# Rebuilding the back half of a fused MetaFormer layer: centred residual and gate logits straight from the first norm and the raw input, and a hand-ordered last unit

## The chip, the cores and the metric

One core of one Trainium2 chip runs the kernel. The metric is device microseconds of a whole execution; the median of several runs is given, and one execution was profiled. The engines are named as in the profile: PE (matrix engine), DVE (vector engine), ACT (scalar engine), POOL (GpSimd), SP (the queue that issues most transfers).

## The reference, cut to what matters

The input `x` has 4 images of 1024 tokens with 64 channels. All arithmetic is fp32.

```
xn  = layernorm(layernorm_c(x)) * g + b                 # front
u   = silu(causal_conv4(xn @ Wx) + cb);  z = xn @ Wz
B, C, dt = split(u @ x_proj);  delta = softplus(dt @ Wdt + b)
h_t = exp(delta_t * A) * h_(t-1) + delta_t * u_t * B_t  # 16 states, scan over 1024 tokens
y   = ((sum_n h*C + u*D) * silu(z)) @ out_proj + skip * xn
x1  = x + layernorm(y) @ proj + proj_b                  # "the residual"
t   = layernorm(x1);  logits = t @ gate_w + gate_b      # route to 1 of 8 experts, capacity 640
out = x1 + prob * expert(t)                             # relu(t @ w1 + b1) @ w2 + b2
```

A token past the capacity of its expert gets only `x1`. A token's place in its expert is its rank, counted over all earlier tokens.

## The kernel before, in words

Tokens are worked on in tiles of 128; an image has T = 8 tiles. The work is cut into V = 5 units: images 0, 1 and 2 whole, then image 3 as six tiles (`CARRY`, unit 3) and two tiles (unit 4, the last). The last unit is never scattered to experts: all eight experts are computed for its 256 tokens ("dense"), and the right one is picked with a one-hot part of the activations.

Every engine has a program of its own, written out by hand and kept in step by semaphores, and every engine works in order. The loops run over units `v` and 16 steps `n` (the 16 states). In step `n` of unit `v` there are:

* `decay` on ACT: `dA = exp(delta*A_n)`, three buffers;
* `drive` (L1079) and `scan` (L1100) on DVE: `Bp = Cp*B_n`, then the scan over the unit's tokens. In unit 4 `drive_pair` (L1086) does two states in one instruction;
* the product `h*C_n` on POOL (L444), four buffers, and its sum into `Yp` on PE (`add_state`, L841);
* slices of `front(v+1, n)`, which prepares the next image, and of `back(v-1, n)`, which finishes the unit before.

`bring_B` and `bring_C` on SP bring each state's row, broadcast over 128 partitions, into four slots each.

`back(v, n)` before the change, by step: 0 gate `yt = Yp*sz` (DVE L1114); 1 mixer output in M0 (PE L852, L857); 2 square and copy `y2` (ACT L613, L615), sum over channels (DVE L1117); 3 inverse root, then one scaled copy for each tile into `n2` (ACT L622; in the last unit one DVE instruction, L1120); 4 to 6 transposes, copies to `bT`, product with `PW` (PE L872, semaphore b_pr); 7 residual = product + x into `rows` (DVE L1127, semaphore b_t1); 8 and 9 the residual is transposed and copied to `bT` (L881, L631); 10 and 11 times the centring matrix `cen` (PE L889), squared and copied (ACT L636, L637, semaphore b_cg); 12 logits (PE L896) and sum of squares (DVE L1131); 13 inverse root, scaled rows (ACT L646), logits scaled, maximum (DVE L1136 to L1141); 14 one-hot choice (DVE L1145 to L1150, semaphore b_oh); 15 ranks (PE L902 to L910, semaphore b_pos) and slot numbers (DVE L1159 to L1176, semaphore b_idx).

POOL then scatters each tile's rows to the experts' slots in DRAM (`scatter`, L483), one indirect transfer a tile. Those of unit `v` are issued in unit `v+2`; those of `CARRY` after the last unit. When they have landed SP loads each expert's 640 rows (L376), and the expert stage runs: `turn` (L982), `up` (L993), `down` (L1003) on PE, ReLU on ACT (L745, L747), an epilogue of nine DVE instructions for each expert, and five indirect stores to `out` by POOL for each (L512). PE starts the expert stage with `turn(0)`, behind all of `back(V-1, n)` up to step 12. The first expert's `down` follows the third chunk's `up`.

## Time and profile before

| what | value |
|---|---|
| median of 3 runs (lowest, highest) | 412.36 us (411.41, 413.70) |
| the profiled execution's own time | 411.15 us |
| its span | 409.4 us |
| busy, of the span | PE 322.9, DVE 317.7, POOL 270.5, ACT 227.7 us |
| unit 0 to 3, from the first `drive` of each | about 65, 69, 70 and 50 us |
| unit 4 and its back | 287 to 334 us |
| expert stage | 334 us to the end |

The span is the time that the profile covers on the core; the execution's own time has 1.75 us more around it. In the rows below, a line has start and duration in us, the engine, the line of the kernel, the operation, what it writes and reads, how many instructions were merged, and in square brackets how long the engine had been idle before and what ended it. Matmuls in fp32 are recorded as two passes, so a product for one tile gives two records.

### The profile page before, as it was taken

The page shows a single profiled execution, that of the slowest core. Times are in us where ns is not written, and L with a number is a line of the kernel's source. Part 1 is how long each engine was busy: PE and PEld are TensorE (multiplying, and loading weights), DVE is VectorE, ACT ScalarE, POOL GpSimd, SP SyncE. Part 2 cuts the span into 40 slices and gives each one's busy share as a digit, 9 for nine tenths or more (in the row PEclk, how much of TensorE's full clock was granted, in tenths as well). Part 3 has the DMA queues.
Part 4 walks back from the last instruction along what each step waited for, and adds up shares of the span by engine and source line. Part 5 has one row for each costly group of instructions (what it writes and reads, how often), then busy time and mean ns, then how long its engine had stood idle before and what let it go on. Part 6 is the DMA issues. An engine that isn't in the chain of part 4 may idle for free. (4 is left out here: it accounts for less than half of the span.)

```text
span 409.4 us, 4291 instructions
## 1 busy us (share of the span) xinstructions
PE 322.9 (79%) x1257; PEld 189.2 (46%) x1257; DVE 317.7 (78%) x358; ACT 227.7 (56%) x405; POOL 270.5 (66%) x204
## 2 busy tenths in 40 slices
PE   7823979667988799897979996995987659999920
PEld 3311423123634344542535553552754437989920
DVE  4899997999997979999896899999475423666740
ACT  5456687618676955679685736454165126464410
POOL 3526837988564788789597689765683520677772
PEclk9965898978899978989975799899587558999975
DMA  5187999999879767888885468993467063000000
GB/s 103 28 291 259 272 262 393 371 286 352 281 275 287 241 198 256 233 282 290 290 278 178 150 190 254 287 284 99 92 132 140 14 178 88 10 12 17 24 11 0
DMA packets 44370, 78.68 MB, mean 192 GB/s; under 512 B 16434, under 2 KB 26477, under 8 KB 44346
## 3 DMA queue, kind: packets, MB, share of 16 engines
q1 hardware_dynamic: 41450, 73.88, 58.7%
q0 software_dynamic: 2896, 4.53, 3.9%
q8 instruction: 10, 0.16, 0.2%
q14 instruction: 14, 0.11, 0.1%
HBM read 72.30 MB, written 7.54 MB: 195 GB/s over the span
## 5 line engine op out<-in xcount | busy, mean ns | idle before, releaser
L444 POOL TENSOR_TENSOR prod<-h,csb 128x1024 f32<-128x1024 f32 (+2 forms) x80 | 153.6, 1922 | 65.8 <-DVE h L1100 36.0
L841 PE MATMUL Yp<-prod,ident 128*128 128x512 f32 (+1 forms) x288 | 145.5, 637 | 18.5 <-POOL prod L444 18.5
L1100 DVE TENSOR_TENSOR_SCAN h<-dA,Bp 128x1024 f32<-128x1024 f32 (+1 forms) x64 | 137.7, 2152 | 4.8 <-ACT hl L602 1.4
L597 ACT ACTIVATE dA<-delta,aneg 128x1024 f32<-128x1024 f32 (+2 forms) x80 | 76.8, 972 | 41.2 <-DVE h L1100 36.8
L841 PEld LDWEIGHTS Yp<-prod,ident 128*128 128x128 f32 x288 | 58.0, 218 | 82.3 <-issue 47.7
L1079 DVE TENSOR_TENSOR Bp<-Cp,bsb 128x1024 f32<-128x1024 f32 (+1 forms) x64 | 74.6, 1166 | 5.3 <-DMA bsb<-bc_rows 3.2
L512 POOL DMA_INDIRECT out_dram<-dA,h x20 | 20.3, 1016 | 24.9 <-DVE dA L1267 19.1
L483 POOL DMA_INDIRECT slots<-rows_,slot x30 | 30.2, 1008 | 6.6 <-issue 4.7
L993 PE MATMUL Cp<-prod,w1s 128*128 128x384 f32 (+1 forms) x64 | 22.0, 469 | 0.0
L1003 PEld LDWEIGHTS Bp<-w2s,prod 128*128 128x128 f32 x160 | 18.9, 192 | 0.3
L1003 PE MATMUL Bp<-w2s,prod 128*128 128x64 f32 x160 | 18.9, 273 | 0.0
L512 POOL DMA_INDIRECT out_dram<-dA,csb x15 | 15.2, 1012 | 4.6 <-issue 4.3
L737 ACT ACTIVATE prod<-Bp 64x384 f32<-64x384 f32 (+1 forms) x16 | 6.9, 429 | 17.7 <-PE Bp L982 17.1
L889 PE MATMUL M<-cen,bT 64*128 64x64 f32 x64 | 11.6, 334 | 5.1 <-ACT bT L631 4.9
L889 PEld LDWEIGHTS M<-cen,bT 64*128 64x128 f32 x64 | 10.7, 244 | 10.4 <-ACT bT L631 7.4
L1253 DVE TENSOR_TENSOR dA<-Bp,b2s 128x320 f32<-128x320 f32 x8 | 3.9, 492 | 14.9 <-PE Bp L1003 14.9
L837 PE MATMUL Yp<-u,diagD 128*128 128x512 f32 (+1 forms) x18 | 13.0, 861 | 2.4 <-ACT xnT L533 2.4
L993 PEld LDWEIGHTS Cp<-prod,w1s 128*128 128x128 f32 x64 | 12.0, 208 | 3.2 <-issue 0.6
L1100 DVE TENSOR_TENSOR_SCAN h<-dA,hl,Bp 128x256 f32<-128x256 f32 x16 | 11.5, 737 | 1.3 <-DVE Bp L1086 0.4
L812 PE MATMUL M<-u,bcT 128*128 128x512 f32 x12 | 6.8, 645 | 6.8 <-ACT u L543 3.6
L591 ACT ACTIVATE Cp<-te 128x1024 f32<-128x1024 f32 x3 | 3.1, 1028 | 16.1 <-DVE Bp L1079 16.1
L793 PE MATMUL M<-ident,fz 128*64 128x128 f32 x24 | 4.0, 321 | 9.9 <-issue 8.9
(251 smaller groups left out, 532.1 us busy)
## 6 DMA issues: line engine op xcount, KB each, us to landing
bsb<-bc_rows SPq DMA_DIRECT2D x48, 512.0 KB, 5.4
csb<-bc_rows SPq DMA_DIRECT2D x48, 512.0 KB, 5.5
bsb<-bc_rows SPq DMA_DIRECT2D x16, 384.0 KB, 4.8
csb<-bc_rows SPq DMA_DIRECT2D x16, 384.0 KB, 4.6
slots<-fill POOLq DMA_DIRECT2D x1, 2600.0 KB, 22.3
bsb<-bc_rows SPq DMA_DIRECT2D x16, 128.0 KB, 3.8
csb<-bc_rows SPq DMA_DIRECT2D x16, 128.0 KB, 4.1
h<-slots SPq DMA_DIRECT2D x4, 325.0 KB, 5.1
```

The costliest lines, as they stand in the source:

```text
L444: po.tensor_tensor(prod[:, k % 4, c], h[:, k % 3, c], csb[:, k % CSLOTS, c], ALU.mult).then_inc(s_pP, 1)
L483: po.indirect_dma_start(slots_dram[:, :], bass.IndirectOffsetOnAxis(ap=slot[:, v % 2, t:t + 1], axis=0), rows(v)[:, t, :], None, bounds_ch ...
L512: po.indirect_dma_start(out_rows, bass.IndirectOffsetOnAxis(ap=xe[e][:, k, R_ID:R_ID + 1].bitcast(I32), axis=0), yo[:, e % 2, k, :], None, ...
L597: ac.activation(dA[:, k % 3, c], at(delta, UNITS[v][0])[:, c], ACT.Exp, scale=aneg[:, n:n + 1]).then_inc(s_dA, 1)
L737: ac.activation(xT[0:C, e % 2, k0 * P:k1 * P], Bp[0:C, 0:(k1 - k0) * P], ACT.Copy).then_inc(e_xT, 1)
L837: te_.matmul(Yp[:, c], diagD[:, :], u[:, b % 2, c], start=True, stop=False, skip_group_check=True)
L841: ins = te_.matmul(Yp[:, c], idn, prod[:, k % 4, c], start=False, stop=(n == 15), skip_group_check=True)
L889: ins = te_.matmul(M1[:, t * C:(t + 1) * C], bT[0:C, (4 * q + t) * P:(4 * q + t + 1) * P], cen[:, :], start=True, stop=True)
L993: te_.matmul(Cp[:, k * HALF:k * HALF + (k1 - k0) * P], w1s[:, e, k * P:(k + 1) * P], xT[:, e % 2, k0 * P:k1 * P], start=True, stop=True).t ...
L1003: ins = te_.matmul(Bp[:, HALF + k * C:HALF + (k + 1) * C], part[:, e % 2, k * P:(k + 1) * P], w2s[:, e, i, :], start=(i == 0), stop=(i == 1))
L1079: ve.tensor_tensor(Bp[:, span(v)], Cp[:, span(v)], bsb[:, k % CSLOTS, span(v)], ALU.mult).then_inc(s_mul, 1)
L1100: ve.tensor_tensor_scan(h[:, k % 3, c], dA[:, k % 3, c], Bp[:, c] if whole(v) else Bp[:, n % 2 * HALF:n % 2 * HALF + LW], hl[:, n:n + 1] i ...
```

## The change: what it does

* **Back.** The normalised mixer output `n2` is made by one DVE instruction in all units, straight from PSUM; `y2` is gone. Both sums of squares come from ACT's accumulator: one Square for each tile with `accum_out` in place of one wide Square and a DVE reduction.
* The centred residual and the logits are one product with 72 columns: `x` transposed (`xrT`) times `cgw = [cen | cen@gate]` plus `bT` times `PWc = PW@cgw`. The residual itself is computed after it (step 9 on PE, step 10 on DVE), is not transposed any more, and nothing on the way to the logits reads it. The raw `x` is transposed on PE in steps 13 and 14 of its own unit (`x_turn`) and copied by ACT in steps 14 and 15 (`x_columns`).
* The steps of `back` move: product 6 and 8, squares 7 and 9, root 10, logits copy and scaling 11, choice 12, ranks 13, slots 14. The second half of the convolution goes from step 3 to 4 on PE and from 4 to 5 on ACT, and on PE it waits for `n2` (b_n2).
* `PWT` and `PWc` cost one more round between PE and ACT before unit 0's steps.
* **Last unit.** The loops run over four units. The last one is an order written by hand: 4 instructions that drive four states each, 16 scans, 8 POOL products of two states in place, 8 pairs of sums on PE, with the parts of `back(CARRY, .)` set between them. Its B and C rows come as 8 transfers of four states into buffers that are free by then; four of the eight are issued within `CARRY`.
* **Expert stage.** The experts' rows no longer use the buffer of `h`. `back(LAST, 13)` comes ahead of `turn(0)`. `down(0)` comes right behind `up(1)`.

```diff
@@ scalar: front, back
-                if n in (3, 4):
-                    q = n - 3
+                if n in (3, 5):
+                    q = n // 2 - 1
...
-                    ac.activation(sq[:, 0:nt, :], tiles(M0[:, 0:nt * C], C, nt), ACT.Square).then_inc(b_sq, 1)
-                    if not last(v):
-                        ac.activation(y2[:, 0:nt, :], tiles(M0[:, 0:nt * C], C, nt), ACT.Copy).then_inc(b_y2, 1)
+                    for t in range(nt):
+                        ins = ac.activation(sq[:, t, :], mixer_bank(v)[:, t * C:(t + 1) * C], ACT.Square,
+                                            accum_out=bs[:, 0, t:t + 1])
+                    ins.then_inc(b_sq, 1)
...
-                    if not last(v):
-                        act.drain()
-                        for t in range(nt):
-                            ins = ac.activation(n2[:, t, 0:C], y2[:, t, :], ACT.Copy, scale=bs[:, 2, t:t + 1])
-                        ins.then_inc(b_n2, 1)
...
+                if n in (7, 9) and quad(v, (n - 7) // 2):
+                    q, m = (n - 7) // 2, quad(v, (n - 7) // 2)
                     act.wait_ge(b_lg, quads(v) + q + 1)
-                    src = tiles(M1[:, 0:m * C], C, m)
-                    ac.activation(sq[:, 4 * q:4 * q + m, :], src, ACT.Square)
+                    src = tiles(turn_bank(v, q)[:, 0:m * (C + E)], C + E, m)
+                    for t in range(m):
+                        ac.activation(sq[:, 4 * q + t, :], src[:, t, 0:C], ACT.Square, accum_out=bs[:, 10, 4 * q + t:4 * q + t + 1])
                     ac.activation(cg[:, 4 * q:4 * q + m, :], src, ACT.Copy).then_inc(b_cg, 1)
@@ tensor: back
+                if n in (6, 8) and quad(v, n // 2 - 3):
+                    q, m = n // 2 - 3, quad(v, n // 2 - 3)
+                    pe.wait_ge(b_n2T, quads(v + 1) if v < CARRY else quads(v) + q + 1)
+                    if q == 1 and v < CARRY:
+                        pe.wait_ge(b_cg, quads(v) + 1)
+                    for t in range(m):
+                        tok, dst = (4 * q + t) * P, turn_bank(v, q)[:, t * (C + E):(t + 1) * (C + E)]
+                        te_.matmul(dst, xrT[:, t0 * P + tok:t0 * P + tok + P], cgw[:, :], start=(t == 0), stop=False,
+                                   skip_group_check=True)
+                        ins = te_.matmul(dst, bT[:, tok:tok + P], PWc[:, :], start=False, stop=(t == m - 1),
+                                         skip_group_check=True)
+                    ins.then_inc(b_lg, 1)
+                if n == 9:
+                    pe.wait_ge(b_cg, quads(v + 1))
                     for t in range(nt):
-                        ins = te_.matmul(M1[:, t * C:(t + 1) * C], bT[:, t * P:(t + 1) * P], PW[:, :], start=True, stop=True)
+                        ins = te_.matmul(proj_bank(v)[:, t * C:(t + 1) * C], bT[:, t * P:(t + 1) * P], PW[:, :], start=True, stop=True)
                     ins.then_inc(b_pr, 1)
@@ vector: back
-                if n == 2:
-                    dve.wait_ge(b_sq, v + 1)
-                    ve.reduce_sum(bs[:, 0, 0:nt], sq[:, 0:nt, :], X).then_inc(b_var, 1)
-                if n == 3 and last(v):
+                if n == 3:
                     dve.wait_ge(b_rs, v + 1)
...
-                if n == 7:
+                if n == 10:
                     dve.wait_ge(b_pr, v + 1)
...
-                if n == 12:
-                    dve.wait_ge(b_cg, quads(v + 1))
-                    ve.reduce_sum(bs[:, 10, 0:nt], sq[:, 0:nt, :], X).then_inc(b_var3, 1)
@@ vector: the last unit
+            drive_four(0)
+            scan_last(0)
+            scan_last(1)
+            back(CARRY, 0)
+            scan_last(2)
+            scan_last(3)
+            drive_four(1)
+            scan_last(4)
+            scan_last(5)
+            scan_last(6)
+            back(CARRY, 3)
+            scan_last(7)
+            drive_four(2)
+            for n in range(8, 12):
+                scan_last(n)
+            drive_four(3)
+            scan_last(12)
+            scan_last(13)
+            back(CARRY, 11)
+            scan_last(14)
+            back(CARRY, 12)
+            scan_last(15)
+            back(CARRY, 10)
+            back(CARRY, 14)
+            for n in (0, 3, 10, 11, 12, 14):
+                back(LAST, n)
@@ scalar: the last unit
+            for n in range(8):
+                decay_last(n)
+            carry(N - 1)
+            for n in range(8, 12):
+                decay_last(n)
+            back(CARRY, 2)
+            back(CARRY, 3)
+            for n in range(12, N):
+                decay_last(n)
+            for n in (5, 6, 7, 9, 10, 11, 12, 13):
+                back(CARRY, n)
@@ gpsimd: the last unit
+            back(CARRY, 13)
+            for p in range(N // 2):
+                products(p)
+                if p < 7:
+                    scatter(CARRY - 1, p + 1, p + 2)
...
+            back(LAST, 13)
+            scatter(CARRY, 0, UNITS[CARRY][2])
@@ tensor: the last unit
+            add_state(CARRY, 15)
+            back(CARRY, 1)
+            add_pair(0)
+            add_pair(1)
+            back(CARRY, 4)
+            back(CARRY, 5)
+            add_pair(2)
+            back(CARRY, 6)
+            back(CARRY, 8)
+            add_pair(3)
+            add_pair(4)
+            back(CARRY, 9)
+            add_pair(5)
+            back(CARRY, 13)
+            add_pair(6)
+            add_pair(7)
+            for n in (1, 4, 6, 9, 13):
+                back(LAST, n)
@@ tensor: expert stage
-                if i >= 2 and i % 2 == 0:
+                if i == 1:
+                    down(0)
+                if i >= 4 and i % 2 == 0:
                     down(i // 2 - 1)
```

## Rows read from the trace of the kernel before

**Rows 1.** Windows: unit 1, and unit 4 beside the back of `CARRY`.

```profile
97.20:166.50 69.30, 60.92 (x211) 31.68 (x210) 62.77 (x53) 48.55 (x75) 48.11 (x23) 0.90 0.79 258
...
287.00:321.00 34.00, 27.96 (x123) 19.44 (x124) 21.51 (x43) 13.96 (x41) 20.53 (x27) 0.70 0.56 110
```

**Rows 2.** Timeline of DVE in units 1 and 2: one step, then the waits.

```profile
109.44 2.28 DVE L1100 TENSOR_TENSOR_SCAN h<-dA,Bp 128x1024 f32<-128x1024 f32 x1
111.75 1.23 DVE L1079 TENSOR_TENSOR Bp<-Cp,bsb 128x1024 f32<-128x1024 f32 x1
...
129.94 0.69 DVE L1127 TENSOR_TENSOR rows_<-M,xs_in 128x512 f32<-128x512 f32 x1 [2.38 <-PE M L872]
...
151.06 0.69 DVE L1131 TENSOR_REDUCE bs<-sq 128x8 f32<-128x512 f32 x1 [2.39 <-ACT cg L637]
...
197.84 0.69 DVE L1127 TENSOR_TENSOR rows_<-M,xs_in 128x512 f32<-128x512 f32 x1 [1.01 <-PE M L872]
...
219.93 0.69 DVE L1131 TENSOR_REDUCE bs<-sq 128x8 f32<-128x512 f32 x1 [3.36 <-ACT cg L637]
...
226.87 0.23 DVE L1136 TENSOR_TENSOR M<-M,bs 128x64 f32<-128x64 f32 x1 [1.61 <-ACT bs L607]
```

**Rows 3.** Timeline of ACT in units 1 and 2.

```profile
105.88 0.60 ACT L613 ACTIVATE sq<-M 128x512 f32<-128x512 f32 x1 [0.66 <-PE M L857]
...
110.22 2.02 ACT L622 ACTIVATE n<-y,bs 128x64 f32<-128x64 f32 x8
...
140.56 1.13 ACT L576 ACTIVATE small<-ex,edge 128x1024 uint8<-128x1024 f32 x1
...
208.46 1.13 ACT L576 ACTIVATE small<-ex,edge 128x1024 uint8<-128x1024 f32 x1
```

**Rows 4.** Timeline of ACT: narrow instructions.

```profile
31.00 0.20 ACT L705 ACTIVATE woT<-M 128x64 f32<-128x64 f32 x1
31.10 0.16 ACT L706 ACTIVATE ggw<-M 64x8 f32<-64x8 f32 x1
...
282.23 0.20 ACT L602 ACTIVATE hl<-h 128x1 f32<-128x1 f32 x1 [1.40 <-DVE h L1100]
```

**Rows 5.** Timeline of PE: products for 8 tiles, and for 6 tiles.

```profile
128.01 1.90 PE L872 MATMUL M<-PW,bT 65*128 65x64 f32 x16
...
293.17 2.82 PE L857 MATMUL M<-woT,yt 128*128 128x64 f32 x12
```

**Rows 6.** Timeline of DVE in unit 4 and behind it.

```profile
286.95 0.70 DVE L1086 TENSOR_TENSOR Bp<-Cp,bsb 128x512 f32<-128x512 f32 x1
...
290.52 0.96 DVE L1114 TENSOR_TENSOR yt<-Yp,sz 128x768 f32<-128x768 f32 x1 [1.89 <-PE Yp L841]
...
301.13 1.39 DVE L1100 TENSOR_TENSOR_SCAN h<-dA,hl,Bp 128x256 f32<-128x256 f32 x2 [0.20 <-ACT dA L597]
...
320.75 0.16 DVE L1176 TENSOR_TENSOR slot<-M,bs 128x6 int32<-128x6 f32 x1
321.77 0.42 DVE L1114 TENSOR_TENSOR yt<-Yp,sz 128x256 f32<-128x256 f32 x1 [0.85 <-PE Yp L841]
...
333.16 0.23 DVE L1150 TENSOR_TENSOR oh<-M,bs 128x16 bf16<-128x16 f32 x1
```

**Rows 7.** The chain that ended last, between unit 4 and the experts.

```profile
321.67 1.01 POOL slots L483
...
330.34 3.19 DMA h<-slots
```

**Rows 8.** Timeline of POOL in the expert stage: first and last of 40.

```profile
349.68 1.00 POOL L512 DMA_INDIRECT out_dram<-dA,h  x1 [19.07 <-DVE dA L1267]
...
400.96 0.97 POOL L512 DMA_INDIRECT out_dram<-dA,bsb  x1 [0.31 <-issue]
```

**Rows 9.** Timeline of ACT and PE around the first `down`.

```profile
340.54 0.47 ACT L747 ACTIVATE prod<-Cp,b1c 128x256 f32<-128x256 f32 x1
...
342.20 2.42 PE L1003 MATMUL Bp<-w2s,prod 128*128 128x64 f32 x20
```

More of the change, by code:

```diff
@@ L487, in _ @@
             last_slot = po.to_reg(E * CAP - 1)
-            for v in range(V):
+            for v in range(LAST):
                 for n in range(16):
@@ L496, in _ @@
                     scan(v, n)
+                    if v == CARRY and n == 15:
+                        scatter(CARRY - 1, 0, 1)
                     if v == 0 and n == 1:
@@ L654, in back @@
                                   bias=float(E * CAP)).then_inc(b_base, 1)
+                if n == 13 and not last(v):
+                    act.drain()
+                    if v >= 2:
+                        act.wait_ge(b_sent, sent(v - 1))
+                    for t in range(nt):
+                        ins = ac.activation(rows(v)[:, t, 0:C], cg[:, t, 0:C], ACT.Copy, scale=bs[:, 12, t:t + 1])
+                    ins.then_inc(b_h3, 1)
             act_set()
@@ L755, in dense_hidden @@
                               bias=b1c[:, j:j + 1]).then_inc(d_hid, 1)
-            for n in range(15):
-                back(V - 1, n)
+            for n in (2, 3, 5, 7, 10, 11, 12):
+                back(LAST, n)
             channels(0)
```

324 lines of the change are left out of this document (187 added, 137 removed).

## Prediction, made before the changed kernel was run

> **What bounds the kernel now.** I read the stages' windows first, then the timeline of each engine in each stage, then the chain that ended last. Three stretches have three different limits.
>
> Units 0 to 3 are bound by DVE. A step is one scan and one drive; from one scan to the next it takes 3.64 us [rows 2], sixteen make 58 us of a unit's 69, and DVE is busy 62.8 of unit 1's 69.3 us [rows 1]. What DVE adds for the back is paid in full, and so is each wait. There are five waits for the back's results: 2.38 and 2.39 us in unit 1, 1.01, 3.36 and 1.61 us in unit 2 [rows 2], together 10.75 us. ACT and PE have idle time there, but they work in order, so what counts is when a result comes.
>
> Unit 4 is bound by the chain of the back of `CARRY`. From the first drive at 286.95 to the last slot number at 320.9 it takes 34.0 us [rows 6], while DVE is busy only 21.5 of 34 us [rows 1]. The granted clock is 0.70 there, so PE spends part of it at its lower level: 12 records for 6 tiles take 2.82 us, against 16 for 8 tiles in 1.90 us in unit 1 [rows 5]. Behind the slots come six scatters, from 321.67 on, and the load of the first expert, 330.34 to 333.53 [rows 7].
>
> The expert stage looks PE-bound in the busy shares, but its end is POOL's. The first of the 40 stores of results starts at 349.68 and the last at 400.96 [rows 8], a mean pitch of 1.315 us, and the idle time between any two is 0.30 us with no engine awaited. So the end hangs on when the first expert's result is ready; work saved on PE later in the stage gains nothing until some 4 us are used up (the eighth expert's stores begin at 395.8, about 4 us after its data).
>
> **Units 1 to 3.** DVE loses two reductions a unit and gains one multiplication of the same 128x512 size. Such an instruction takes 0.69 us [rows 2] and moves the next one by 0.6, so the net is 0.6 us a unit, 1.8 us in all. The waits are another matter. The residual, which was in step 7, is in step 10, and PE now computes its product only when ACT has written both halves of `cg`. The second half is ACT's work of step 9, behind four long instructions of the front whose last ends at 140.56 + 1.13 = 141.7 in unit 1 and at 209.6 in unit 2 [rows 3].
>
> What is added on ACT is a Square for each tile with an accumulator output, which the trace doesn't show. Let p be its pitch. The lower bound is 0.10 us, the distance of two narrow copies from PSUM (31.00 to 31.10); the upper one is 0.20 + 0.20 = 0.40 us, such a copy and a one-column instruction behind it that overlap in nothing [rows 4]. Eight scaled copies of this shape ran at 0.25 [rows 3]. [...]
>
> The Trainium skill, "ScalarE: Activation LUTs", section "What ACT_TABLE_LOAD costs", gives 186 ns + 0.833 ns a column with immediate operands and an overlap of about 93 ns; "VectorE: DVE Perf Modes", section "Two Vector instructions with no wait between them", says of a VectorE op with an accumulator output that it is two instructions. The first agrees with the narrow copies ahead (0.20 us, starts 0.10 apart). If ScalarE does the second too, the estimate from these pages is 239 - 93 + 93 = 239 ns a tile, and the sum below would end 2.2 us earlier.
>
> The mixer's output was ready for ACT at 105.9 [rows 3]. Eight squares (2.8 us), a decay and the roots (about 1.8 us) end near 110.5, and DVE comes for them at the end of step 3, about 112.4: no wait there, and it stays so up to p = 0.59. In its place, the second half of the convolution comes a step later on PE, which delays the Silu and the front behind it by some 0.6 us; one `bT` copy fewer on ACT gives back 0.5. So I move the end of the long instructions by 0.2: to 141.9 and 209.8.
>
> Then come 4p + 0.35 = 1.75 us for the squares and the copy, and 2.0 us for the product (1.90 [rows 5] and a handover): b_pr at 145.65 and 213.55. DVE comes for it three steps after the place where it waited before: 129.94 - 2.38 + 3 x 3.64 = 138.5 in unit 1, and 196.83 + 10.9 = 207.75 in unit 2. The waits are 7.15 and 5.8 us, together 12.95 against 10.75: **2.2 us lost**. Steps 11 to 14 should have none: the logits' copy waits for the residual (one PSUM bank), but DVE has a whole step of 3.6 us between the two, and ranks and slots come from DVE itself. Behind PE's wait in step 9 are the sums of the products; POOL may be three products ahead of them, DVE three scans ahead of POOL, and the wait of PE (some 6 us, under two steps) stays inside that. Unit 3 has no front, ACT is free, and the wait is none. So units 1 to 3 come to -1.8 + 2.2 = **+0.4 us**.
>
> Costed at nothing: `x_turn` and `x_columns` (8 transposes, 2 copies a unit, in place of the residual's transposes), beside the scans; were ACT the limit they would cost 1.1 us a unit. The round for `PWc` (about 0.3 us) delays unit 1's front, which ends far ahead of DVE. The four transfers of 512 KB in `CARRY` join a window at about 225 GB/s, where unit 1 has 258 [rows 1]; should they delay a row, each costs at most 1.7 us. On SP they stand ahead of the C and B rows, which are issued some four steps ahead of use.
>
> **Unit 4.** I count from the first drive, D. The sum of `CARRY`'s last state ends at D+3.5 as before (the gating then starts at 290.52 [rows 6]); PE's two products for six tiles take 2.8 us each at this clock [rows 5], so the mixer output is there at D+9.0, as before. From here: squares 6p = 2.1 (11.2 with a handover); root 0.65 (11.85); `n2` on DVE 0.55 (12.45), which three scans behind the second drive have waited for; transposes 1.1 and the two `bT` copies, behind four decays on ACT (14.6); the sums of one pair and the 72-column products, 24 records at the mid of the two rows, 3.3 (17.6); squares and copies of the second half 2p + 0.27, with the first half's 4p + 0.35 beside the products (19.3); root 0.65, copy of the logits 0.2 (20.2). DVE has the four drives (1.23 each) and the scans (0.65 to 0.7 each, [rows 6]) up to state 13 done at 19.4, so it waits 0.8; scaling 1.1 (21.3), a scan, choice 0.85 (22.85), a scan, residual 0.55 (24.05), slots 1.4 (**25.5**). PE's ranks need 0.9 and are done at 23.8. POOL's products and its scatters of unit 2 take 2.6 us for a pair, and the last product ends at 24.8. Against 34.0 that is **8.5 us less**. The gain is the residual's leg (product, sum, transpose, copy, 4 to 5 us of handovers), two reductions, and the waits for single rows of B.
>
> The six scatters and the first load behind them stay, so the first expert can start at 333.8 - 8.5, D+38.3. The other input of that start is the last unit's own back. It ran from 321.77 to 333.39, 11.6 us [rows 6]; from the new gating at D+25.6 it would end at 37.2 even if nothing in it were shorter, and 0.5 for the ranks that PE now does ahead of `turn(0)` makes 37.7. So the scatters still decide, by 0.6 us or more.
>
> **Expert stage.** `down(0)` started at 342.20 to 342.35, behind the third chunk's products. Its operands were there at 340.54 + 0.47 = 341.0 [rows 9]. Placed ahead it starts there: **1.3 us less** until POOL's first store. PE idles about 0.6 us for it, within the 4 us that it has.
>
> **Sum.** +0.4 - 8.5 - 1.3 = -9.4 us. The profiled execution took 411.15 us (span 409.4 and 1.75 around), so 401.75; the median of the runs is 1.2 above that execution, so **403.0 us**.
>
> **Rivals.** (a) *As summed*, 403.0; its own range 400.5 to 406. Chance 0.5.
>
> (b) *The accumulated Square is cheap*, p = 0.25 as the scaled copies or less. Twenty tiles of it lie on the path (four in each of units 1 and 2, twelve in unit 4): 20 x 0.10 = 2.0 us, 401.0; at p = 0.10 it is 5.0 us, 398. For it: the narrow copies overlap by half. Against: no copy has to give a sum. Chance 0.15.
>
> (c) *The wait moves and grows*. PE stands in step 9 for ACT, and the front's products and the sums stand behind it; if the front of the next image comes later by a step, ACT's long instructions come later too, and the wait in step 10 is 3.6 us longer in units 1 and 2 each. 403.0 + 7.2 = 410.2. If only one unit suffers, 406.6. For it: ACT and PE already wait for each other in steps 9 to 12 of these units. Against: DVE waits in neither before step 10. Chance 0.2.
>
> (d) *The last unit's back decides the start of the experts*, since all of it, ranks too, stands ahead of `turn(0)`. At the low clock its narrow products may take twice as long, 2 us on 37.7, which gives D+39.7, 1.4 us later: 404.4. Chance 0.07.
>
> (e) *Slower.* One mechanism: the Square with accumulator as the price of a tile, on ACT, in every back. Above p = 0.59 DVE waits in step 3 as well, with 8 tiles a unit. At p = 0.9: 8 x 0.31 in three units, 4 x 0.55 in two, 12 x 0.55 in unit 4, 7.4 + 4.4 + 6.6 = 18.4 us, 421.4. It decides from about p = 0.72 on, where 20 x 0.37 + 24 x 0.13 = 10.5 has eaten the gain. That is far above the 0.40 bound. Chance 0.05.
>
> (f) *The change does little*: the hand order of unit 4 makes DVE wait for ACT or PE about as long as before, for instance because four decays and all squares stand in one queue; a chain of 31 us in place of 25.5 leaves 3.9 us of the gain, 408.5. Chance 0.03.
>
> **The numbers.** The predicted time is (a). Down to 398.5 the range takes in most of (b), up to 409.5 most of (c) and (d). A difference of 0.5% (2.1 us) is about what a measurement of this kernel tells from none: faster means under 410.3, slower over 414.4. From (a), (b), (d), (f) and most of (c): faster 0.86; same, (c) when both units suffer in full or a little more, 0.08; slower, (e) and a worse (c), 0.06.
>
> **What would show it.** In the profile after: DVE's waits in units 1 and 2 should be one each, in front of the residual in step 10, released by PE's product, 6 to 7 us long; none in front of `n2`. Squares of 128x64 should repeat every 0.35 us with whatever reads the sum. In unit 4, the last slot number 25.5 us behind the first drive of four, and the first scatter 0.7 us later. The first store of results 8.5 + 1.3 us earlier from the first drive on, and from there 40 at 1.315 us. I am wrong if DVE waits in step 3 or in steps 11 to 14, if the sum is read out more slowly than 0.2 us, if the first load of an expert's rows lands and PE isn't there, or if POOL's stores get gaps.

## The result, and the profile after

| what | before | after |
|---|---|---|
| median (lowest to highest), 10 runs each | 412.25 us (411.06 to 415.72) | 423.29 us (419.51 to 425.03) |
| the profiled execution's own time | 411.15 us | 423.27 us |
| its span | 409.4 us | 421.6 us |
| DVE busy | 317.7 us | 313.9 us |

The ratio is 1.0252, with the 95% interval [1.0215, 1.0290]: the change makes the kernel slower by 2.5%, and 423.3 lies far above the forecast of 403.0 and above its range. Medians here are of all runs and ratios are of the fast runs alone, so that a ratio is not always the quotient of two medians. DVE was relieved as planned (3.8 us less busy), so what it gained was more than lost in waits.

First the clearest rows, those of DVE in units 1 to 3 (one at least stands for each kind of wait of over 0.6 us). They answer to [rows 2]:

```profile
101.39 1.23 DVE L1249 TENSOR_TENSOR yt<-Yp,sz 128x1024 f32<-128x1024 f32 x1 [1.13 <-PE Yp L947]
...
113.27 0.68 DVE L1252 TENSOR_TENSOR n<-M,bs 128x512 f32<-128x512 f32 x1
...
136.88 2.29 DVE L1238 TENSOR_TENSOR_SCAN h<-dA,Bp 128x1024 f32<-128x1024 f32 x1 [1.25 <-ACT dA L666]
...
150.62 0.69 DVE L1259 TENSOR_TENSOR rows_<-M,xs_in 128x512 f32<-128x512 f32 x1 [10.18 <-PE M L992]
...
155.45 0.23 DVE L1265 TENSOR_TENSOR M<-M,bs 128x64 f32<-128x64 f32 x1 [0.68 <-ACT M L717]
...
228.30 0.69 DVE L1259 TENSOR_TENSOR rows_<-M,xs_in 128x512 f32<-128x512 f32 x1 [11.46 <-PE M L992]
233.54 0.23 DVE L1265 TENSOR_TENSOR M<-M,bs 128x64 f32<-128x64 f32 x1 [1.09 <-ACT M L717]
239.73 0.44 DVE L1281 TENSOR_TENSOR oh<-M,bs 128x64 bf16<-128x64 f32 x1 [1.20 <-POOL earlier L516]
...
258.40 1.23 DVE L1249 TENSOR_TENSOR yt<-Yp,sz 128x1024 f32<-128x1024 f32 x1 [2.46 <-PE Yp L947]
```

The residual (L1259, step 10) waits 10.18 us in unit 1 and 11.46 us in unit 2, each time for PE's product L992. In step 3 (L1252, which writes `n2`) there is no wait. Before, the five waits of these units came to 10.75 us [rows 2]; these two alone make 21.64.

The last unit and the way to the first expert, on DVE and POOL, against [rows 6 and 8]:

```profile
306.46 1.23 DVE L1214 TENSOR_TENSOR Bp<-Cp,trel 128x1024 f32<-128x1024 f32 x1
...
326.53 0.22 DVE L1265 TENSOR_TENSOR M<-M,bs 128x48 f32<-128x48 f32 x1 [2.90 <-ACT M L717]
...
334.30 0.16 DVE L1306 TENSOR_TENSOR slot<-M,bs 128x6 int32<-128x6 f32 x1
335.22 1.01 POOL L531 DMA_INDIRECT slots<-rows_,slot  x1 [1.52 <-DVE slot L1306]
...
360.96 0.97 POOL L576 DMA_INDIRECT out_dram<-dA,csb  x1 [18.36 <-DVE dA L1417]
368.23 0.97 POOL L576 DMA_INDIRECT out_dram<-dA,csb  x1 [1.02 <-DVE dA L1417]
...
413.06 0.97 POOL L576 DMA_INDIRECT out_dram<-dA,bsb  x1 [0.30 <-issue]
```

From such landmarks the 12.2 us of span can be placed:

| stretch, us | before | after | difference | predicted |
|---|---|---|---|---|
| start to the first drive of the last unit | 286.95 | 306.46 | **+19.5** | +0.4 |
| that drive to the last slot number | 34.0 | 28.0 | -6.0 | -8.5 |
| last slot number to the first store of results | 28.8 | 26.5 | -2.3 | -1.3 |
| first store to the end of the span | 59.7 | 60.6 | +0.9 | 0 |

So the last unit and the expert stage gave 7.3 us of the 9.8 that were forecast, and units 0 to 3 lost 19.5 us. The starts of the units (L1249) divide that: 0.8 before unit 1's back, 8.3 in unit 1, 9.9 in unit 2, 0.5 in unit 3, where no front is beside the back.

### The profile page after: what moved, and what is told of

The parts are those of the page before. It is cut to its first block and busy times, and to the rows that moved or that the text cites. A ratio compares the mean times of both kernels' runs of the same rounds, so it can differ in the third digit from the quotient of the medians.

```text
span 421.6 us, 4312 instructions
## 1 busy us (share of the span) xinstructions
PE 327.4 (78%) x1263; PEld 192.0 (46%) x1263; DVE 313.9 (74%) x348; ACT 227.8 (54%) x491; POOL 270.6 (64%) x197
## 5 line engine op out<-in xcount | busy, mean ns | idle before, releaser
L492 POOL TENSOR_TENSOR prod<-h,csb 128x1024 f32<-128x1024 f32 (+1 forms) x64 | 142.1, 2221 | 66.2 <-DVE h L1238 34.9
L947 PE MATMUL Yp<-prod,ident 128*128 128x512 f32 (+1 forms) x256 | 131.5, 647 | 22.8 <-POOL prod L492 22.8
L947 PEld LDWEIGHTS Yp<-prod,ident 128*128 128x128 f32 x256 | 50.9, 213 | 85.4 <-issue 48.8
L666 ACT ACTIVATE dA<-delta,aneg 128x1024 f32<-128x1024 f32 (+1 forms) x64 | 69.1, 1092 | 33.5 <-DVE h L1238 31.2
L576 POOL DMA_INDIRECT out_dram<-dA,csb x30 | 30.7, 1023 | 27.9 <-DVE dA L1417 20.6
L1259 DVE TENSOR_TENSOR rows_<-M,xs_in 128x512 f32<-128x512 f32 (+1 forms) x4 | 2.6, 656 | 23.2 <-PE M L992 23.2
L992 PE MATMUL M<-PW,bT 65*128 65x64 f32 x60 | 12.0, 382 | 6.8 <-ACT cg L708 6.8
L992 PEld LDWEIGHTS M<-PW,bT 65*128 65x128 f32 x60 | 11.6, 294 | 9.0 <-ACT cg L708 8.8
L984 PE MATMUL M<-cgw,xrT 64*128 64x72 f32 x60 | 14.1, 318 | 1.0 <-ACT bT L701 1.0
L986 PE MATMUL M<-PWc,bT 65*128 65x72 f32 x60 | 14.3, 323 | 0.0
L984 PEld LDWEIGHTS M<-cgw,xrT 64*128 64x128 f32 x60 | 9.5, 198 | 6.9 <-issue 3.7
## 6 DMA issues: line engine op xcount, KB each, us to landing
slots<-fill POOLq DMA_DIRECT2D x1, 2600.0 KB, 23.4
bcs<-bc_rows SPq DMA_DIRECT2D x2, 512.0 KB, 12.2
```

Source lines behind the costliest of these rows:

```text
L492: po.tensor_tensor(prod[:, k % 4, c], h[:, k % 3, c], csb[:, k % CSLOTS, c], ALU.mult).then_inc(s_pP, 1)
L576: po.indirect_dma_start(out_rows, bass.IndirectOffsetOnAxis(ap=xe[e][:, k, R_ID:R_ID + 1].bitcast(I32), axis=0), yo[:, e % 2, k, :], None, ...
L666: ac.activation(dA[:, k % 3, c], at(delta, UNITS[v][0])[:, c], ACT.Exp, scale=aneg[:, n:n + 1]).then_inc(s_dA, 1)
L947: ins = te_.matmul(Yp[:, c], idn, prod[:, k % 4, c], start=False, stop=(n == 15), skip_group_check=True)
L984: te_.matmul(dst, xrT[:, t0 * P + tok:t0 * P + tok + P], cgw[:, :], start=(t == 0), stop=False, skip_group_check=True)
L986: ins = te_.matmul(dst, bT[:, tok:tok + P], PWc[:, :], start=False, stop=(t == m - 1), skip_group_check=True)
```

## Why the wait grew: PE and ACT beside it

Unit 1 on PE, steps 7 to 10, in the kernel after:

```profile
130.37 1.12 PE L915 MATMUL M<-u,wdt 128*128 128x512 f32 x2 [0.69 <-ACT bcs L615]
131.42 0.44 PE L984 MATMUL M<-cgw,xrT 64*128 64x72 f32 x2
131.79 0.44 PE L986 MATMUL M<-PWc,bT 65*128 65x72 f32 x2
...
134.01 0.44 PE L986 MATMUL M<-PWc,bT 65*128 65x72 f32 x2
134.29 1.93 PE L947 MATMUL Yp<-prod,ident 128*128 128x512 f32 x4
136.05 1.02 PE L915 MATMUL M<-u,wdt 128*128 128x512 f32 x2
...
141.59 1.93 PE L947 MATMUL Yp<-prod,ident 128*128 128x512 f32 x4
146.91 3.67 PE L992 MATMUL M<-PW,bT 65*128 65x64 f32 x16 [3.40 <-ACT cg L708]
```

And on ACT:

```profile
137.11 0.69 ACT L625 ACTIVATE tabs<-M,dtb 128x512 f32<-128x512 f32 x1 [0.36 <-PE M L915]
...
144.62 1.13 ACT L640 ACTIVATE small<-ex,edge 128x1024 uint8<-128x1024 f32 x1
145.66 0.20 ACT L707 ACTIVATE sq<-M 128x64 f32<-128x64 f32 x1
145.76 0.19 ACT L707 ACTIVATION_READ_ACCUMULATOR sq<-M 128x1 f32 x1
145.85 0.21 ACT L707 ACTIVATE sq<-M 128x64 f32<-128x64 f32 x1
...
146.44 0.42 ACT L708 ACTIVATE cg<-M 128x288 f32<-128x288 f32 x1
```

Read backwards, this is one chain. DVE's residual waits for L992; PE starts L992 only when ACT has written the second half of `cg` (L708), and has been idle for 3.40 us by then; ACT does the four Squares of that half behind four long instructions of the front (the last is L640); these begin when `tabs` and `trel` are there, for which ACT waited on PE's product L915 of the front; and L915 stood on PE behind the first block of 72-column products (131.42 to 134.3) and a sum of products. Each of the three engines stands in order behind the other two.

How far L640 slid against the kernel before can be read from the two traces of unit 1: it ends at 145.75, there at 141.69 [rows 3], 4.06 us earlier. PE begins the mixer's second product 1.06 us later (104.36 against 103.30); from there to the front's first convolution product it takes 8.68 us instead of 7.00 (+1.68), since its lower level lasts longer there; the second half of the convolution, which comes a step later, costs 0.58; the block of 72-column products in place of the 8-tile product between the two L915 costs 1.22; and one copy less on ACT gives back 0.48.

With the forecast's terms for unit 1, in us: L640 ends at 145.75, not 141.9 (+3.85); squares, copy and handover take 1.16, not 1.75 (-0.6); the product takes 3.7, not 2.0 (+1.7). The result is there at 150.6, 5.0 later than forecast; DVE itself is there at 140.4, 1.9 later than forecast. The wait is 10.2 instead of 7.15 us.

## The experiments

The kernels of one group ran on the same chip beside the kernel before; the row "after" is repeated from above and ran elsewhere, beside 412.25 us. "D" is the start of the first drive of the last unit. Waits, D, the end of the slot arithmetic and the start of the last store are those of one profiled execution each; "own time" is what that execution took, which can lie 2 us beside the median.

| kernel | median, us | own time | ratio to before [interval] | waits in step 10, us | D | slots done | last store |
|---|---|---|---|---|---|---|---|
| after, for reference | 423.29 | 423.27 | 1.0252 [1.0215, 1.0290] | 10.18, 11.46 | 306.46 | 334.5 | 413.06 |
| e1, ACT order | 410.66 | 410.12 | 0.9957 [0.9914, 1.0000] | 6.36, 4.95 | 294.68 | 320.4 | 399.91 |
| e2, split products | 415.23 | 415.43 | 1.0096 [1.0045, 1.0147] | 6.21, 10.19 | 300.26 | 324.8 | 405.22 |
| e4, residual a step later | 414.38 | 412.35 | 1.0077 [1.0033, 1.0121] | 5.26, 5.26 (step 11) | 296.69 | 323.5 | 402.14 |
| e3, before with `down(0)` early | 411.73 | 413.25 | 0.9999 [0.9957, 1.0041] | - | 287.50 | 322.4 | - |

For e1 to e4 the kernel before had a median of 411.16 us (29 runs).

D also holds what the units before it lost. A measure without that is the time from the start of PE's first mixer product (L960 in the kernel after, which reads `sk` and `xnT`) to the start of DVE's residual in the same unit:

| kernel | unit 1, us | unit 2, us |
|---|---|---|
| after | 48.18 | 48.54 |
| e8 (units 0 to 3 as after) | 48.52 | 48.52 |
| e1 | 43.19 | 43.22 |
| e2 | 43.34 | 47.63 |
| e7 | 46.51 | 46.73 |
| e6 | 38.50 | 40.22 |

**e1: ACT's order.** One step of the back goes ahead of the front's work on ACT, nothing else.

```diff
-                    if v and n < 7:
+                    if v and (n < 7 or n == 9):
                         back(v - 1, n)
...
-                    if v and n >= 7:
+                    if v and n >= 7 and n != 9:
                         back(v - 1, n)
```

> The changed kernel with one thing moved: on ACT, the four Squares and the copy of step 9 (second half of cg) stand ahead of the front's four long instructions of step 9, no longer behind them. Theory A: DVE's waits of 10.2 and 11.5 us in step 10 come from ACT's order. The 72-column products of the second half were done at 141.6, ACT wrote the copy at 146.8, PE idled 3.4 us for it, and then ran the residual's product at its lower level in 3.67 us. Moved ahead, the copy is there 4 us earlier, PE doesn't idle and the product takes about 2 us: each wait falls by 5 to 6 us, 423.3 - 11 = 412, range 409 to 416. Rival B: PE is the limit of these steps, since the new products take 3 us a half instead of 1.9; then PE is only ready for the residual's product when it was, the waits fall by less than 1.5 us each, and the time stays above 420.

Measured 410.66 us, 3% below the kernel after and within the range of theory A. Timeline of PE in e1, unit 1:

```profile
134.22 3.59 PE L947 MATMUL Yp<-prod,ident 128*128 128x512 f32 x4
...
143.18 1.93 PE L947 MATMUL Yp<-prod,ident 128*128 128x512 f32 x4
144.95 1.90 PE L992 MATMUL M<-PW,bT 65*128 65x64 f32 x16
```

PE has no idle time ahead of L992 and needs 1.90 us for it, at the full level. D comes 11.8 us earlier than in the kernel after, of which the two waits give 10.3. Measured in the unit itself, the residual comes 5.0 and 5.3 us earlier. So the place of four Squares and a copy in ACT's queue was worth most of the loss. A wait of 6.36 and 4.95 us is left: the products of 72 columns end at 143.2 only, and a sum and the residual's own product stand behind them. The first line shows the sum behind the first block of 72-column products: 3.59 us, with no idle time ahead of it, where 1.93 is the full level.

**e2: the 72-column products in two loops.** Four tiles times `cgw`, then four tiles times `PWc`, instead of the two alternating for each tile.

```diff
                         te_.matmul(dst, xrT[...], cgw[:, :], start=(t == 0), stop=False,
                                    skip_group_check=True)
+                    for t in range(m):
+                        tok, dst = (4 * q + t) * P, turn_bank(v, q)[:, t * (C + E):(t + 1) * (C + E)]
                         ins = te_.matmul(dst, bT[...], PWc[:, :], start=False, stop=(t == m - 1),
```

> The changed kernel with the 72-column products in two loops: first x times cgw for all tiles of a half, then bT times PWc, in place of the two in turn for each tile. The records show 0.37 us for one such product in two passes, where products of 64 columns written in such loops take 0.24. Theory A: the cost is in the turn, two products in a row into the same columns of a bank, the second waiting for the first. Then a product takes 0.24 to 0.27 us, each half is 0.9 us shorter, and the time is 2 to 4 us lower, 420. Rival B: the cost is that of 72 columns or of the different weights; then the records stay at 0.37 us and the time stays within 1 us of 423.3.

Measured 415.23: 8 us below the kernel after, where at most 4 were expected. Timeline of PE in e2, unit 1:

```profile
126.44 1.13 PE L915 MATMUL M<-u,wdt 128*128 128x512 f32 x2 [0.69 <-ACT bcs L615]
...
129.49 1.93 PE L947 MATMUL Yp<-prod,ident 128*128 128x512 f32 x4
131.25 1.02 PE L915 MATMUL M<-u,wdt 128*128 128x512 f32 x2
132.11 1.88 PE L947 MATMUL Yp<-prod,ident 128*128 128x512 f32 x4
133.92 1.11 PE L984 MATMUL M<-cgw,xrT 64*128 64x72 f32 x8
134.96 1.11 PE L988 MATMUL M<-PWc,bT 65*128 65x72 f32 x8
135.91 1.93 PE L947 MATMUL Yp<-prod,ident 128*128 128x512 f32 x4
142.11 2.74 PE L994 MATMUL M<-PW,bT 65*128 65x64 f32 x16 [4.27 <-ACT cg L708]
```

Four products start 1.04 us before the next four, 0.26 us each, where the alternating ones have a pitch of 0.37 us. PE's busy time on these two lines falls from 28.4 to 16.8 us over the kernel. The records of one block take 0.9 us less. The second L915 of the front starts at 131.25 instead of 136.05, and ACT's last long instruction ends at 140.94 instead of 145.75, but only 0.9 of these 4.8 us come from the block: the first L915, ahead of every 72-column product of the unit, already starts at 126.44 instead of 130.37. Of these 3.9 us, 0.9 are the earlier start of PE's mixer product, and the other 3.0 lie between that product and the first L915, where PE runs at the full level in e2 and at the lower one in the kernel after. That stretch differs from execution to execution whatever the edit: 27.93 and 26.60 us in the kernel after, 24.89 and 28.26 in e2.

What the loops do give shows in the time between the two L915. In units 1 and 2 of the six kernels with two loops (e2, e5, e6, e9, e10, e11) it is 4.80 or 4.81 us, and the sum of products behind the block takes 1.93 us each time. In the same units of the five with alternating products (after, e1, e4, e7, e8) it is 5.7 to 8.1 us, and that sum takes 3.0 to 3.7 us in nine cases of ten. In unit 2 of the kernel after:

```profile
210.28 2.99 PE L947 MATMUL Yp<-prod,ident 128*128 128x512 f32 x4
```

So behind an alternating block PE falls to its lower level with no idle time in the block or behind it, and that, with 1.1 to 1.8 us a block, is more than the block's own 0.9. The expectation left this out. The wait in unit 1 falls by 4.0 us, and in unit 2 by 1.3 only, since there the stretch up to the first L915 takes 1.7 us longer than in the kernel after.

**e4: DVE takes the residual a step later**, and the logits are scaled from `cg` directly, so that ACT's copy of them (which waited for the residual) is gone.

```diff
-                if n == 10:
+                if n == (10 if v >= CARRY else 11):
                     dve.wait_ge(b_pr, v + 1)
...
-                    dve.wait_ge(b_lgt, v + 1)
+                    if v < CARRY:
+                        dve.wait_ge(b_t1, v + 1)
...
-                    link(ve.tensor_tensor(work(1, nt), work(0, nt), ...
+                    link(ve.tensor_tensor(work(1, nt), cg[:, 0:nt, C:C + E], ...
```

> The changed kernel with the residual on DVE in step 11 in units 1 to 3's backs of whole images (the last two backs keep their place), and the logits scaled from cg directly, so that ACT's copy of them and its wait for the residual are gone. Theory A: the product's time is set by ACT and PE, not by DVE, so it stays where it is, DVE comes 3.6 us later for it, each wait falls by 3.6 us, and the waits of 0.7 and 1.1 us for the copy go too: 423.3 - 9 = 414, range 411 to 417. Rival B: DVE's scan of step 11 needs what PE and POOL do behind their own waits (sums, products, decays); then the wait only changes its name and the time stays above 420.

Measured 414.38 us, as theory A had it; D is 9.8 us earlier than after, in an execution that was itself 2 us faster than the median. PE's product comes as late in the unit as in the kernel after, still 3.68 us long; only DVE asks for it 3.6 us later. But ACT's lateness then shows somewhere else:

```profile
140.46 2.29 DVE L1232 TENSOR_TENSOR_SCAN h<-dA,Bp 128x1024 f32<-128x1024 f32 x1 [2.67 <-ACT dA L666]
149.28 0.69 DVE L1253 TENSOR_TENSOR rows_<-M,xs_in 128x512 f32<-128x512 f32 x1 [5.26 <-PE M L986]
```

**e3: one part alone.** The kernel before with `down(0)` behind `up(1)`, as the change has it.

> The kernel before with one edit of the change: the first expert's down product right behind the second chunk's up. Theory A: the end is set by POOL's 40 stores in a row, so the time falls by as much as the first store comes earlier, 1.3 us (2.3 us was seen between slots and first store in the changed kernel): 411, range 410 to 411.5. Rival B: the end is set by PE, whose idle time there costs 0.6 us: 412.9.

The ratio is 0.9999, with an interval of 0.4% on either side: no gain is seen, nor a loss that could tell the two theories apart, and the trace tells why. PE goes from `turn` to `down` in 7.07 us instead of 8.42, but the first store comes 29.6 us behind the slots, not 28.8. DVE, in order, has the last unit's rank arithmetic ahead of the first expert's epilogue, and that waits for PE's ranks:

```profile
346.34 0.18 DVE L1167 TENSOR_TENSOR M<-M,oh 128x16 f32<-128x16 f32 x1 [10.97 <-PE M L910]
```

The change puts these ranks ahead of `turn(0)`; only with that can an earlier `down(0)` reach POOL.

Then four kernels, with 412.32 us for the kernel before (11 runs):

| kernel | median, us | own time | ratio to before [interval] | waits in step 10 or 11, us | D | slots done | last store |
|---|---|---|---|---|---|---|---|
| e5, e1 + e2 + e4 | 403.33 | 403.86 | 0.9794 [0.9743, 0.9844] | 2.52, 1.29 (logits) | 289.94 | 313.3 | 393.64 |
| e6, e1 + e2 | 403.34 | 402.84 | 0.9815 [0.9759, 0.9872] | 1.39, 3.31 | 288.25 | 312.8 | 392.63 |
| e7, PE's product in step 10 | 419.22 | 416.93 | 1.0203 [1.0144, 1.0262] | 9.67, 9.62 | 301.59 | 327.3 | 406.72 |
| e8, `down(0)` back | 423.05 | 422.83 | 1.0282 [1.0216, 1.0349] | 11.39, 11.45 | 306.21 | 334.2 | 412.62 |

**e5 and e6: the edits together.** e5 is e1, e2 and e4 in one kernel, e6 is e1 and e2.

> The changed kernel with three edits that each gave 8 to 13 us alone: ACT's Squares of step 9 ahead of the front's long instructions, the 72-column products in two loops, and the residual of whole images on DVE in step 11 with the logits scaled from cg. Theory A (all three shorten one and the same wait, that of DVE for the residual's product, 5.0 to 6.4 us a unit after the first edit): the gains don't add up. The loops take 1 us and the later step 3.6 us of what is left, 2 to 4 us more than the order alone; a wait of 0 to 2 us remains, and the time is 3 to 7 us below the kernel before, ratio 0.983 to 0.993. Rival B: each edit also hits a wait of its own and the gains add up, 423.3 - 30 = 393. Rival C: with the wait gone, ACT's decays or POOL's products end DVE's next wait, and the time stays at the kernel before's.

> The changed kernel with ACT's Squares of step 9 ahead and the 72-column products in two loops. Theory A: 1 us less in each of units 1 and 2 than with the order alone (the first half's products let the step product of the front start 0.5 us earlier, the second half's end 0.5 earlier), and 1 to 2 us in the last unit: ratio 0.985 to 0.995 to the kernel before. Rival B: the products aren't on the path once the order is right; ratio as with the order alone, 0.996.

Both are about 2% below the kernel before, lower than the expected ranges (0.983 to 0.993 for e5, 0.985 to 0.995 for e6), though the intervals reach into them. Since the kernels ran in different sessions, the gains are best added by the ratios: below the kernel after, e1 gives 2.95, e2 1.56 and e4 1.75 points, e6 4.37 and e5 4.58. So e1 and e2 add up (4.5 against 4.4): what is left of the wait in e1 hangs on PE, and there the loops count in full. The late residual adds nothing that can be measured on top of the two. In e6 D is 288.25, only 1.3 us later than in the kernel before. Timeline of PE and DVE in e6, unit 1:

```profile
138.86 2.00 PE L994 MATMUL M<-PW,bT 65*128 65x64 f32 x16 [0.21 <-ACT cg L708]
...
140.90 0.69 DVE L1261 TENSOR_TENSOR rows_<-M,xs_in 128x512 f32<-128x512 f32 x1 [1.39 <-PE M L994]
```

In e5 the residual has no wait, and what waits is the scaling of the logits, for ACT's root in step 10:

```profile
147.78 1.24 DVE L1262 TENSOR_TENSOR M<-cg,bs 128x64 f32<-128x64 f32 x1 [2.52 <-ACT bs L685]
```

**e7: PE's product a step later** (units 0 to 2), so that PE does the next sum of products instead of standing idle.

```diff
-                if n == 9:
+                if n == (9 if v >= CARRY else 10):
                     pe.wait_ge(b_cg, quads(v + 1))
```

> The changed kernel with one edit on PE: in the backs of whole images the residual's product stands in step 10, behind the front's gate product and one more pair of sums, in place of step 9. ACT's order is the changed kernel's. Theory A: what made the waits longer than ACT's order alone is that PE stands idle for 3.4 us and then runs the product at its lower level, 3.67 us for eight tiles where 1.9 was usual. With 3 us of work in the idle time, the product starts when cg is there and takes about 1.9 us: each wait falls by 1.5 to 2 us, and the sums behind it are at full speed too, 3 to 5 us in all, 419. Rival B: the level is set by more than this idle time and the product still takes 3.6 us; then nothing is won, 423 or more.

```profile
148.29 2.00 PE L992 MATMUL M<-PW,bT 65*128 65x64 f32 x16 [0.62 <-ACT cg L708]
...
150.33 0.69 DVE L1259 TENSOR_TENSOR rows_<-M,xs_in 128x512 f32<-128x512 f32 x1 [9.67 <-PE M L992]
```

Measured 419.22 us, as theory A had it. The product takes 2.00 us behind 0.62 us of idle, against 3.67 behind 3.40, but starts 1.4 later, since PE first does a sum. Measured in the unit itself the residual comes 1.7 and 1.8 us earlier, inside the 1.5 to 2 that were expected; the waits of step 10 fall by 0.5 and 1.8, since in unit 1 DVE comes 1.2 us earlier for it too. Of D's 4.9 us, 2.4 come from these two waits. The rest goes with smaller waits that are absent here: decay 1.25 (absent in e8 as well, so not by this edit), logits 0.68 and 1.09, the gating (L1249) of unit 2 0.86; the gating of unit 1 waits 1.7 us longer.

**e8: the kernel after with `down(0)` behind the third chunk again.**

> The changed kernel with the first expert's down product back behind the third chunk's up. Theory A: in the kernel before, moving it alone gained nothing because DVE did the last unit's rank arithmetic ahead of the first expert's epilogue and waited for PE's ranks in the third chunk; in the changed kernel the ranks are done before, so there the place of down counts: PE's first turn to first down grows by 1.3 to 2.1 us and so does the time, 425. Rival B: POOL's stores hide it (their first start moves, but gaps of 1 us behind the first expert's five stores close), 423.5.

No difference in time, as rival B had it. The first store comes 27.2 us behind the slots instead of 26.5, but POOL has no gap after the first expert: its stores run from 361.39 to 412.62, 51.2 us for 39 steps, where the kernel after takes 52.1 with the gap of 1.02 us at 368.23. What the early `down(0)` gives to the first store it takes from the second expert.

The last three ran beside 413.51 us for the kernel before (17 runs, 406.42 to 418.59, more scatter than elsewhere). e9 is e5 with ACT's root of the logits' sums in step 9 for whole images, e10 is e9 with `down(0)` behind the third chunk, and e11 is e5 itself once more.

```diff
-                if n == 10:
+                if n == (10 if v >= CARRY else 9):
                     act.wait_ge(b_cg, quads(v + 1))
                     inverse_root(10, nt).then_inc(b_rs3, 1)
```

> The version with all three edits, and ACT's inverse root of whole images taken into step 9 too, ahead of the front's long instructions. Theory A: with the residual out of the way DVE's next wait was 2.5 and 1.3 us for that root (it stood behind four long instructions, a decay and the gate); ahead of them it is there in time, the two waits vanish, and the time falls by 3 to 4 us against the same kernel without it: 400, ratio 0.965 to 0.975 to the kernel before. Rival B: the front's chain is 0.6 us later for it, and POOL's add in front of the one-hot choice (waits of 1.2 to 2.4 us in unit 2) grows by as much; then the time stays at 403.

> That version with the first expert's down product back behind the third chunk's up. Two theories of the end, as before. In the changed kernel this edit moved the first store by 1 us and the end by nothing, since POOL's stores had gaps of 1 us that closed. If POOL's stores without a gap set the end, as in all these kernels, moving down can only cost what the gap leaves: 0 to 1 us, same ratio within 0.3%.

> The version with the three edits again, to have it on the same chip as the one with the early root. Expected: its ratio of 0.979 again, within its interval, 3 to 4 us above the early root if theory A of that run holds, the same if B does.

| kernel | median, us | ratio to before [interval] | mean clock, profiled execution |
|---|---|---|---|
| e9 | 407.54 | 0.9917 [0.9863, 0.9971] | 0.860 |
| e10 | 405.68 | 0.9858 [0.9743, 0.9972] | 0.889 |
| e11 (same as e5) | 408.86 | 0.9883 [0.9756, 1.0010] | 0.860 |

The three can't be told apart, so theory A of e9 (3 to 4 us, ratio at most 0.975) is not borne out, and whether e10 costs 0 to 1 us stays undecided. In e9 the wait for the root is gone and another takes its place, in the choice, for POOL's count of earlier tokens (2.44 us in e11):

```profile
226.89 0.44 DVE L1278 TENSOR_TENSOR oh<-M,bs 128x64 bf16<-128x64 f32 x1 [4.76 <-POOL earlier L516]
```

e11 also measures how far one kernel's result repeats: 0.9794 in the one session, 0.9883 in the other, so the gain of the version with all three edits over the kernel before is 1.2% in the one and 2.1% in the other. The profiled spans are 402.1 and 407.6 us, with mean granted clocks of 0.884 and 0.860.

## Why the prediction was wrong, point by point

1. **Units 1 to 3, "+0.4": the failed step.** Its mechanism held: one wait a unit, in step 10, released by L992, none at `n2`, no wait of that kind in unit 3. Its size did not: the stretch lost 19.5 us. The term that failed first is "I move the end of the long instructions by 0.2". In unit 1 it moved by 4.06 us. The two parts that the forecast had counted came out as priced (0.58 and -0.48, for 0.6 and -0.5). What it had put at nothing is the new 72-column block in PE's queue ahead of the front's second L915 (1.2 us there; 2.25 in unit 2, and 2.9 in unit 1 of e8, where the sum behind the block runs at the lower level), and 2.7 us that came before the block, from a later start and PE's lower level in the mixer's products. The second term is "2.0 for the product": behind 3.40 us of idle time it ran at the lower level and took 3.67 (1.90 in e1, 2.00 in e7). And the forecast saw that ACT's second Squares stand behind the four long instructions, but not that this order was the thing to change: undoing it alone takes back 3% (e1), and with the loops (e6) the stretch is 1.3 us longer than in the kernel before, where +0.4 was forecast for the change.
2. **Small waits, "Steps 11 to 14 should have none"**: wrong. The logits' copy comes 0.68 and 1.09 us late, the choice waits 1.20 for POOL, a scan 1.25 for its decay, and the gating (L1249) at unit starts 1.13, 0.86 and 2.46 for the sums, and the choice in unit 3 0.92. They are 9.6 us in all, and the profiled execution of the kernel before had none of them. Not all are shown to be the change's: in e3, whose units 0 to 3 are the kernel before, the gating of unit 1 waits 2.71 us, and in e8, whose units 0 to 3 are the kernel after, the first gating wait and the decay's 1.25 are absent while the residual of unit 1 waits 1.2 us longer. The account of the 19.5 us is then 21.64 - 10.75 = 10.9 in step 10, 9.6 in small waits, less the 1.8 of saved work: 18.7. Most of the other 0.8 is in two COPY_PREDICATED of units 1 and 2, which take 1.83 and 1.48 us where they took 1.30 each. The sum held "under two steps" of PE's wait harmless; e7, where PE's sum isn't held up, has no wait for the logits' copy.
3. **The accumulated Square.** Taken at 0.35, a value that no run shows; measured 0.20: a pair of ACTIVATE and ACTIVATION_READ_ACCUMULATOR, each starting 0.10 behind the last, so that the next Square starts while the read-out's record of 0.20 still runs. Rival (b) had the price right, and it helped: 0.6 us a unit for four tiles. Rival (e) is refuted; the kernel became slower without it. The rules cited ahead, the Trainium skill, "VectorE: DVE Perf Modes", section "Two Vector instructions with no wait between them", and "ScalarE: Activation LUTs", section "What ACT_TABLE_LOAD costs", gave an estimate of 0.239 us; the trace agrees in kind (two instructions on ScalarE too) and is 0.04 below in size. The forecast's "agrees with the narrow copies" was loose: by the same figures such a copy of 64 columns takes 0.239 us and the next starts 0.146 behind it, where the rows have 0.20 and 0.10.
4. **Rival (c)** named the mechanism, "the wait moves and grows", but priced it at one step's length a unit, 410.2. The measured waits exceed the forecast ones by 3.0 us in unit 1 and 5.7 in unit 2; the rest is point 2. A chance of 0.06 for slower was too low for this: the price of one step was no bound, as unit 2 shows.
5. **Unit 4, "-8.5": -6.0.** The chain was read rightly. The size was missed in "24 records, 3.3". That is a slip already: 1.90 us for 16 records and 2.82 for 12 have their mid at 0.177 us a record, which makes 4.2. Measured are 6.3 us from 318.58 on, since PE fell to the lower level within the block, from a pitch of 0.37 us a product to 0.63, and DVE waited 2.90 us at the logits instead of 0.8. At the full level throughout the block takes 4.4 us (e1 and e7), and the stretch 25.7, so the forecast of 25.5 owes its nearness there to terms that were too high, the squares for one. In two loops the block takes 3.3 us (e6, 303.2 to 306.6), and the stretch 24.5 us (e2, e6) and 23.4 (e5).

```profile
319.69 0.44 PE L986 MATMUL M<-PWc,bT 65*128 65x72 f32 x2
320.06 0.57 PE L984 MATMUL M<-cgw,xrT 64*128 64x72 f32 x2
...
324.35 0.70 PE L986 MATMUL M<-PWc,bT 65*128 65x72 f32 x2
```

6. **Scatters decide the start of the experts** (against rival (d)): right. PE's transposes waited 2.02 us for the load, not the other way round:

```profile
347.21 0.82 PE L1083 MATMUL Bp<-ident,csb 128*64 128x128 f32 x3 [2.02 <-DMA csb<-slots]
```

7. **`down(0)`, "-1.3"**: -2.3 to the first store, but +0.9 in gaps of POOL, so -1.4 to the end. The sum was right by luck: in e8, without the early `down(0)`, the first store still comes 1.6 us earlier behind the slots than in the kernel before, and the early `down(0)` adds 0.7. As a claim about `down(0)` alone it was wrong, since e3 (alone: nothing) and e8 (taken away: nothing measurable) show that its gain needs the ranks' earlier place and is given back by the second expert.

8. **The four transfers in `CARRY`**, "at most 1.7 us" each: 512 KB at the 225 GB/s that the sentence names are 2.3 us. Nothing hangs on it; in unit 3 DVE had no wait for a row of B.

Open: what decides PE's level between the mixer's products and the front's first L915. It makes up to 3.4 us of a unit (24.9 to 28.3 us over all kernels), and in e2 it is most of the difference between unit 1 and unit 2 (3.4 us; the residual's product, 2.74 and 3.68 us, gives 0.9). No run isolates it. Open too is whether the change between `cgw` and `PWc` or the writing of the same columns twice in a row makes the alternating products slow; the loops of e2 change both.

## What to carry to other kernels

When a value is taken off a chain, look up in which in-order queue its new producer stands, and walk that queue back through every engine that it waits for: here the residual left the critical chain and hung on DVE all the same, by way of PE's wait, ACT's queue and again PE. The order of five small instructions on ACT was worth 3% (12.6 us between the medians), more than the 7.3 us that the last unit and the expert stage gained. A part tested alone can show nothing (e3). Whether edits add up has to be measured: order and split do (e1, e2, e6), the later residual on top of them doesn't (e5). With order and split set right (e6, one session) the idea of the change does give 403.3 us, 1.9% under the kernel before.

## What the hardware showed that was not expected

* Two accumulating products of 64 and 65 rows by 72 columns cost 0.37 us each when they alternate on the same columns, 0.26 when four of the one kind are followed by four of the other (e2), both at the full level. At the lower level the alternating ones cost 0.63. Behind the first alternating block of units 1 and 2 the next sum of products took 3.0 to 3.7 us in nine cases of ten, behind the same block in two loops 1.93 in twelve of twelve.
* A sum from ACT's accumulator costs 0.10 us behind its Square: ACTIVATION_READ_ACCUMULATOR has a duration of 0.20 but overlaps its neighbours.
* Idle PE time came with a slower product behind it: the 16 records of L992 took 3.67 us behind 3.40 us of idle, 3.68 behind 2.45 (e4), 2.74 or 3.68 behind 4.27 (e2), 2.33 or 2.00 behind 1.0, 2.00 behind 0.2 and 0.6, and 1.90 or 2.00 with none. But idle time is not the only thing that goes before the lower level, as the sums behind the alternating blocks show.
* The same kernel profiled twice had mean granted clocks of 0.884 and 0.860 and spans of 402.1 and 407.6 us (e5, e11), so differences of 1% between sessions say nothing.
